# The last steps of an inverse square root move from the preparing stage to the end of the next one

### What is the reference?

```python
def _gin_conv(x, edge_index, Wa, ba, Wb, bb):
    agg = jax.ops.segment_sum(x[src], dst, num_segments=x.shape[0])
    h = jnp.maximum((x + agg) @ Wa + ba, 0.0)
    return h @ Wb + bb
...
deg = jax.ops.segment_sum(jnp.ones_like(src, dtype=x.dtype), dst, num_segments=n_nodes)   # edges and self loops
deg_inv_sqrt = jnp.where(deg > 0, jax.lax.rsqrt(jnp.maximum(deg, 1.0)), 0.0)
def _gcn_layer(x, W, b, src, dst, deg_inv_sqrt, n_nodes):
    xw = x @ W
    norm = deg_inv_sqrt[src] * deg_inv_sqrt[dst]
    return jax.ops.segment_sum(xw[src] * norm[:, None], dst, num_segments=n_nodes) + b
...
h = jnp.maximum(_layernorm(x), 0.0)
x = x + gin_conv(relu(gin_conv(h)))          # two GIN layers
h = jnp.maximum(_layernorm(x), 0.0)
x = x + relu(gcn_layer(relu(gcn_layer(h))))  # two GCN layers
```

### What was edited?

The degrees and their root become tiles that outlive the first block. The four VectorE instructions of `inverse_root` leave `prepare` and `count_pass`, and stand behind the pipeline of `gin_first` on VectorE. The root on ScalarE stays where it was.

```diff
@@ graph_kernel
             "rsdeg": sb("rsdeg", [P, sh.S * T]),
+            "deg": sb("deg", [P, sh.S * T]),
+            "sqdeg": sb("sqdeg", [P, sh.S * T]),
@@ prepare
-        deg = sb("deg", [P, S * T])
-        sqdeg = sb("sqdeg", [P, S * T])
-        rs0 = sb("rs0", [P, S * T])
...
-                nc.scalar.activation(sqdeg[:, :], deg[:, :], ACT.Sqrt).then_inc(root_ready, 1)
+                nc.scalar.activation(c["sqdeg"][:, :], c["deg"][:, :], ACT.Sqrt).then_inc(root_ready, 1)
...
-                dve.wait_ge(root_ready, 1)
-                inverse_root(nc, dve, c, deg, sqdeg, rs0, d, 9 + NB + 7)
@@ count_pass
                     dve.wait_ge(root_ready, 1)
-                    inverse_root(nc, dve, c, deg, sqdeg, rs0, d, 0)
@@ gin_first
+        rs0 = sb("rs0", [P, S * T])
...
-        b_done, b_read = sem("b_done"), sem("b_read")
+        b_done, b_read, root_step = sem("b_done"), sem("b_read"), sem("root_step")
...
                 run_pipeline(dve, sh, step, -4, S, K)
+                inverse_root(nc, dve, c, c["deg"], c["sqdeg"], rs0, root_step, 0)
```

More of the change, by code:

```diff
@@ L561, in _ @@
                     dve.wait_ge(spread_done, b + 1)
-                    nc.vector.tensor_scalar(deg[:, b * SB * T:(b + 1) * SB * T], bank[b][:, 0:SB * T], 1.0, None,
+                    nc.vector.tensor_scalar(c["deg"][:, b * SB * T:(b + 1) * SB * T], bank[b][:, 0:SB * T], 1.0, None,
                                             ALU.add).then_inc(deg_ready, 1)
@@ L623, in count_pass @@
         hot_c = sb("hot_c", [EP, 8, NCOL], BF16)
-        deg = sb("deg", [P, NCOL])
-        sqdeg = sb("sqdeg", [P, NCOL])
-        rs0 = sb("rs0", [P, NCOL])
         bank = [ctx.enter_context(nc.psum_tensor(f"n_pb{i}", [P, 512], F32)) for i in range(len(SPLITS))]
         made, dst_in, split, hot_ready, counted = sem("made"), sem("dst_in"), sem("split"), sem("hot"), sem("counted")
-        deg_ready, root_ready, d = sem("deg"), sem("root"), sem("dve")
+        deg_ready, root_ready = sem("deg"), sem("root")
         with nc.Block() as block:
@@ L710, in _ @@
                     for n, (lo, hi) in enumerate(SPLITS):
-                        nc.vector.tensor_scalar(deg[:, lo:hi], bank[n][:, 0:hi - lo], 1.0, None,
+                        nc.vector.tensor_scalar(c["deg"][:, lo:hi], bank[n][:, 0:hi - lo], 1.0, None,
                                                 ALU.add).then_inc(deg_ready, 1)
                     dve.wait_ge(root_ready, 1)
-                    inverse_root(nc, dve, c, deg, sqdeg, rs0, d, 0)
                 with dve.Else():
```

### What did one profiled run look like?

One profiled execution on the slowest core, in us unless ns is written; L12 is line 12 of the kernel. 1 busy time (PEld: TensorE's weight loads), 2 busy tenths in 40 slices (PEclk: granted clock), 3 DMA queues, 4 the chain that ended last, 5 costly groups with the idle time before them and its releaser, 6 DMA issues. The chain is left out here.

```text
span 3970.2 us, 99458 instructions
## 1 busy us (share of the span) xinstructions
PE 3668.3 (92%) x24072; PEld 3205.2 (81%) x24172; DVE 3246.4 (82%) x10284; ACT 2760.8 (70%) x6087; POOL 2283.7 (58%) x2607
## 2 busy tenths in 40 slices
PE   2799999999999899999999999988989987888888
PEld 2699999999999788888888888877777776777776
DVE  6899999999999688888888888875666656778777
ACT  0688888888888699999999999985555553222222
POOL 4555555555554544444444444427777776777776
PEclk9999999999999999999999999999999999999999
DMA  1445555454554678787778887766777777999998
GB/s 31 133 161 166 165 163 166 161 168 161 166 164 147 198 248 251 247 250 248 251 247 250 248 250 248 249 200 202 220 217 221 219 218 228 295 289 293 287 285 263
DMA packets 392341, 851.06 MB, mean 214 GB/s; under 512 B 70815, under 2 KB 72228, under 8 KB 392258
## 3 DMA queue, kind: packets, MB, share of 16 engines
q1 hardware_dynamic: 310664, 667.95, 48.3%
q0 software_dynamic: 79360, 181.48, 19.7%
q10 hardware_dynamic: 2266, 1.06, 0.1%
HBM read 542.09 MB, written 308.51 MB: 214 GB/s over the span
## 5 line engine op out<-in xcount | busy, mean ns | idle before, releaser
L1488 POOL DMA_INDIRECT c_gat<-g_rows,c_ix x980 | 963.0, 983 | 368.6 <-issue 261.5
L1247 POOL DMA_INDIRECT b_gat<-h,b_ix x588 | 611.8, 1040 | 273.5 <-POOL b_ix L1244 150.6
L1510 DVE SCALAR_TENSOR_TENSOR c_v<-c_psZ,rsdeg,bg_sb 128x128 f32<-128x128 f32 x1568 | 441.3, 344 | 379.9 <-PE c_psZ L1573 365.7
L1013 POOL DMA_INDIRECT a_xg<-in_x_dram,a_ix x588 | 592.7, 1008 | 274.6 <-POOL a_ix L1010 150.9
L1537 ACT ACTIVATE c_sums<-c_psT 128x512 f32<-128x512 f32 x392 | 234.0, 597 | 644.3 <-PE c_psT L1565 640.6
L1565 PE MATMUL c_psT<-c_hot,c_gat 128*128 128x364 f32 (+5 forms) x2352 | 609.8, 394 | 0.0
L1565 PEld LDWEIGHTS c_psT<-c_hot,c_gat 128*128 128x128 f32 x2352 | 414.7, 190 | 131.3 <-issue 74.7
L47 PE MATMUL a_psB<-w_hi,a_at_lo 128*128 128x256 f32 x1568 | 514.9, 328 | 0.3 <-DVE a_at_lo L1074 0.3
L48 PE MATMUL a_psB<-w_lo,a_at_hi 128*128 128x256 f32 x1568 | 442.0, 282 | 0.0
L49 PE MATMUL a_psB<-w_hi,a_at_hi 128*128 128x256 f32 x1568 | 441.7, 282 | 0.0
L1573 PE MATMUL c_psZ<-wg,c_sums 128*128 128x128 f32 x3136 | 415.2, 276 | 0.0
(11 more groups left out here) (178 smaller groups left out, 9593.2 us busy)
## 6 DMA issues: line engine op xcount, KB each, us to landing
h<-a_hout SPq DMA_DIRECT2D x196, 512.0 KB, 3.1
b_own<-h SPq DMA_DIRECT2D x196, 512.0 KB
c_own<-g_rows SPq DMA_DIRECT2D x392, 256.0 KB
x<-b_xs SPq DMA_DIRECT2D x196, 256.0 KB, 2.0
g_rows<-b_hn SPq DMA_DIRECT2D x196, 256.0 KB, 3.6
g_rows<-c_res SPq DMA_DIRECT2D x196, 256.0 KB
c_xs<-x SPq DMA_DIRECT2D x196, 256.0 KB
a_xg<-in_x_dram SPq DMA_DIRECT2D x195, 256.0 KB, 3.4
```

The lines of the kernel that those rows point to most:

```text
L1013: pool.indirect_dma_start(xg[:, r, T + w, :], None, x, bass.IndirectOffsetOnAxis(ap=ix[:, r, w:w + 1], axis=0)).then_inc(gath_loaded[r], 16)
L1247: pool.indirect_dma_start(gat[:, r, w, :], None, h1, bass.IndirectOffsetOnAxis(ap=ix[:, r, w:w + 1], axis=0)).then_inc(gath_loaded[r], 16)
L1488: pool.indirect_dma_start(gat[:, p // 2, k, :], None, g, bass.IndirectOffsetOnAxis(ap=ix[:, here, w:w + 1], axis=0)).then_inc(gath_loaded[ ...
L1510: ins = nc.vector.scalar_tensor_tensor(out=v[:, p, t, :], in0=psZ[p][:, t * D:(t + 1) * D], scalar=c["rsdeg"][:, ds(s * T + t, 1)], in1=bi ...
```

### How long did it take before?

| what | value |
|---|---|
| median of 3 runs | 3973.41 us (3964.15 to 3977.0) |
| the profiled execution: time, span | 3972.0 us, 3970.2 us |
| TensorE busy | 3668.3 us, 92% |
| VectorE busy | 3246.4 us, 82% |
| ScalarE busy | 2760.8 us, 70% |
| GpSimd busy | 2283.7 us, 58% |

### What happened to the run time?

Change in run time: -0.27%.

The changed kernel takes 3959.1 us (median of 16 runs, 3956.51 to 3963.58) against 3969.86 us for the kernel before (median of 16 runs, 3964.15 to 3977.0). The ratio is 0.9973, with a 95% interval of 0.9965 to 0.9981: about 10.7 us less, and 7.5 to 13.9 us by the interval.

What follows compares the result with a forecast made beforehand. Where the change acts, the prediction took the kernel to be bound by hand-overs between stages, each waiting for every engine. Its terms, -8.05 + 1.3 = -6.8 us from 3973.4 us, gave 3966.6 us, between 3957 and 3975.

Steps and rivals of the forecast that it cites:

- the four instructions were pure delay at the end of the preparing stage: End of preparing stage: nothing in the GIN layer reads rsdeg, so 8.05 us come off and the layer starts sooner.
- most of the chain hides behind VectorE's last work in the first GIN layer: End of first GIN layer: 6.8 us of the moved chain hide in the drain, 1.3 us come back as later hand-over.
- the hand-over at the end of that layer might need 4.24 us behind VectorE and so come 3.5 us late: End of first GIN layer: new tail costs its whole length again, median near 3976 us; slower by over 0.3%: chance 0.04.
- the rest of the kernel only starts earlier: Everything outside the two hand-overs: claimed only to start earlier, with no term of its own in the sum.

### Why was the prediction right, and which step of it missed?

The main cause of the gain is that the four VectorE instructions (the chain) no longer stand at the end of the preparing stage, where every engine waited for them: the next stage began 8.17 us sooner. About 2.3 us of that were lost again, some 1.1 at the start of the first GIN layer and 1.15 at its end, where the chain now stands. With the whole change, but the layers' tiles kept at their old addresses, the second GIN layer so began 5.92 us sooner than in the kernel before (1303.02 against 1308.94 us), and the kernel took 3962.66 us against 3967.7 us, ratio 0.9983 (0.9974 to 0.9992), 6.7 us less. The rest of the gain is a side effect, new addresses of the layers' tiles, worth 2.6 us by the pace of the tiles.

- That the four instructions were pure delay at the end of the preparing stage: right. The forecast took 8.05 us off; the next stage's first VectorE instruction came at 100.49 us instead of 108.66, 8.17 us sooner. In the kernel before, ScalarE's root had ended at 92.86 us and TensorE's last matmuls at 93.46, so no other engine took over the end.
- That most of the chain hides behind VectorE's last work in the first GIN layer: right. The forecast returned 1.3 us. From the issue of the last store to the next layer it was 5.79 us, against 4.64 us before: 1.15 us. With the four instructions left out altogether it was 4.60 us.
- That the hand-over at the end of that layer might need 4.24 us behind VectorE and so come 3.5 us late: it did not. The next layer started 1.99 us behind VectorE, about the 2.0 us that it started behind the store's landing before. (Even 3.5 us late would have left 4.6 of the 8.05 us as a gain; to come out slower it would have needed the spread of the runs.) The hand-over at the end of the preparing stage still needed 3.99 us behind VectorE in the changed kernel. It has two skipped blocks, `count_pass` and a `general_pass`, where the one at the end of the layer has one; that this makes the difference was not tried.
- That "the rest of the kernel only starts earlier": this step missed, twice.
  - The first GIN layer lost time at its start. Its second group of TensorE matmuls took 2.81 us instead of 1.64, and VectorE's first cast of a tile came 27.44 to 27.54 us behind the layer's first instruction in the three traces in which the chain doesn't stand in the preparing stage (moved; moved with the tiles at the old addresses; left out), against 26.16 and 26.36 us in the two in which it does. At the old addresses this 1.1 us stays to the end of the layer. It goes with the place of the chain; why this group of matmuls then takes as long as the first was not tried and stays open.
  - The two tiles that now live longer move every later tile by 6272 bytes per partition. With this shift alone and the instructions in their old place, a tile of the first GIN layer took 6.003 us instead of 5.990 and one of the second 6.816 us instead of 6.842, the same as in the changed kernel; with the shift undone and the rest of the change kept, both paces were those of before. Over 196 tiles that is +2.6 and -5.2 us, 2.6 us less in all. The shift alone measured 0.9993 (0.9984 to 1.0002); the pace shows it, the total time does not by itself.
- The sum so becomes -8.17 + 1.1 + 1.15 - 2.6 = -8.5 us, where -6.8 us was forecast and -10.7 us (-7.5 to -13.9) was measured. The other 2.2 us are within the interval. In the traces the first GCN layer begins 7.7 us sooner than before (2672.84 against 2680.56 us), and the GCN layers behind it scatter too much from trace to trace to tell more (the last one 649.9 to 657.3 us over five traces, in no order that goes with the addresses).
- Part of the agreement is luck. The two terms that the forecast left out, +1.1 and -2.6 us, have opposite signs, and the range given, 3957 to 3975 us, also holds the 3969.86 us of the kernel before. The time of 3966.6 us was too high by 7.5 us, of which 3.5 us are the base: it started from a median of 3973.4 us of three runs, and 16 runs gave 3969.86.

Most of the chain's length is its first instruction: the reciprocal took 5.03 us for 128x784 floats where the multiplication behind it took 0.98. The Trainium skill, VectorE: DVE Perf Modes, section "First, the fixed hardware budget", says that the reciprocal runs as an iterative divide with a repeat count instead of a Newton step; the trace agrees with a slow divide, 5.1 times the multiplication.

### What carries over to other kernels?

At a hand-over that all engines pass together, look for the engine that leaves last, and move what the next stage doesn't read behind an engine's last work in a stage where the others drain; what it then costs is about its end less the landing of the last store, here 1.2 us of 8.08 (the hand-over came 1.15 us later). Then look at the start of the stage that now begins sooner, which here gave back 1.1 us. A tile given a longer life moves the addresses of all later tiles, and that can be worth as much as a few microseconds either way: compare the pace of a tile in every stage, and take long-lived tiles from the other end of SBUF when the layers' layout is to stay as it was.

### What did the runs show of the hardware that was not expected?

Tiles at addresses 6272 bytes further on changed TensorE's pace in layers where it has no idle time: 512-column matmuls of one form went from 391 or 392 to 396 ns, of another from 396 or 397 to 392 ns (by the recorded starts from 228.9 to 233.3 ns and from 234.2 to 230.0 ns to the next matmul), and the pace of a tile by +0.22% and -0.39%, the same in every trace with the same addresses. The Trainium skill, SBUF — State Buffer, section "SBUF: two separate sides", says that on the engines' side only the port pair shared by VectorE and GpSimd is contended for and that TensorE never waits on anyone. No run here shows whether these matmuls waited for anyone; what the runs show is a pace that changes with the addresses alone. What in the address does it (the place of the operands to each other, or of another engine's traffic) was not tried and stays open.
